# Graph layer and expert routing: preparation and sort in one block, the edge walk reordered in beats, shorter rings of gathered rows

### Which function is being tuned?

```python
xn = _layernorm(x)
q, k, v = ((xn @ W + b).reshape(n, 8, 32) for W, b in ((Wq, bq), (Wk, bk), (Wv, bv)))
logits = einsum('ehd,ehd->eh', q[dst], k[src]) / sqrt(32)
seg_max = segment_max(logits, dst, n)
expv = exp(logits - seg_max[dst])
agg = segment_sum(expv / segment_sum(expv, dst, n)[dst] * v[src], dst, n)
h = gelu(agg + (xn @ Wskip + bskip))
x = x + layernorm(xn + h) * gamma + beta
# second layer, on x2 = _layernorm(x)
h = x2 @ W_gat                                   # 4 heads x 4 experts
e = leaky_relu(a_src[src] + a_dst[dst], 0.2)
alpha = softmax of e over the edges into each node
scores = mean over heads of layernorm(segment_sum(h[src] * alpha, dst) + b_gat)
w = softmax of the two largest scores
out = x + sum over those experts of w * (gelu(x2 @ W1 + b1) @ W2 + b2)
```

### What was edited?

The three blocks of the preparation become one. Normalising and emptying the projection's PSUM move from VectorE to ScalarE and GpSimd (biases enter as a matmul), TensorE makes 14 node tiles before the sort's first flip and two or three between later ones, and x is stored tile by tile. In the walk each beat works on different steps at once: the product of step s + 4, the maximum of step s, the message of step s - 1, the sums of step s - 2. The running maxima are kept in bf16 and raised in place; the rise is subtracted first, and ScalarE clips it and takes its exponent. ScalarE also makes the offsets and issues the loads of queries and resets. Gathers run over groups instead of steps, written out one by one, into a ring of eight groups that SyncE releases. In the routing the ring of gathered rows has eight groups instead of 32. Removed lines stand in the kernel above.

```diff
-AHEAD = 4
-LOADS = RUN + LOOP - 1
+OHR = 9
+PS = 4
+KVR = 8
+LEAD = 2
+RLEAD = 0
...
-RING = 32
+RING = 8
...
+        X_PARTS = ((0, 7), (7, 28), (28, NW))
+        BETWEEN = (14, 3, 2, 3, 2, 3, 2, 3, 2, 3, 2, 3, 2, 3, 2)
...
+        def order(tile, flip):
+            w = 0
+            for f, n in enumerate(BETWEEN):
+                for _ in range(n):
+                    tile(w)
+                    w += 1
+                flip(f)
+            assert w == NW
...
+                for w in range(NW):
+                    rows = slice(w * P, (w + 1) * P)
+                    sp.wait_ge(ok["kv"], w + 1)
+                    sp.dma_start(k.kv_d[rows, :], kv[w % PS][:, :]).then_inc(kv_stored[w % PS], 16)
+                    sp.wait_ge(ok["skip"], w + 1)
+                    sp.dma_start(k.xs_d[rows, 0:2 * D], xs[w % LOOP][:, :]).then_inc(xs_stored[w % LOOP], 16)
+                    sp.wait_ge(ok["lo"], w + 1)
+                    sp.dma_start(k.q3_d[rows, :], q3[w % PS][:, :]).then_inc(q3_stored[w % PS], 16)
+                    for g, (a, b) in enumerate(X_PARTS):
+                        if w == a:
+                            sp.wait_ge(x_in[g], 32 if g == 2 else 16)
+                    sp.dma_start(k.xs_d[rows, 2 * D:3 * D], x_sb[:, w, :]).then_inc(ok["kept"], 16)
...
+                    act.copy(q3[s][:, 0:D], qs_ps[p][:, 0:D]).then_inc(ok["hi"], 1)
+                    act.copy(qf[p][:, :], qs_ps[p][:, 0:D]).then_inc(ok["qf"], 1)
+                    act.copy(kv[s][:, :], kv_ps[p][:, :]).then_inc(ok["kv"], 1)
+                    act.copy(xs[w % LOOP][:, D:2 * D], qs_ps[p][:, D:2 * D]).then_inc(ok["skip"], 1)
...
+                for n in range(NG):
+                    if n >= 4:
+                        pool.wait_ge(kv_landed[n % 4], 16 * G * (n // 4))
+                        pool.sem_inc(ok["ring_seen"], 1)
+                    if n >= KVR:
+                        pool.wait_ge(ok["used"], n - KVR + 1)
+                    for t in range(n * G, (n + 1) * G):
+                        pool.indirect_dma_start(out=KV[:, t % (KVR * G), :], out_offset=None, in_=k.kv_d,
+                                                in_offset=bass.IndirectOffsetOnAxis(ap=k.src_i[:, t:t + 1], axis=0)
+                                                ).then_inc(kv_landed[n % 4], 16)
...
+                for n in range(NG):
+                    if KVR <= n + LEAD < NG:
+                        old = n + LEAD - KVR
+                        end = sp.value_load(k.last_tab[0:1, old:old + 1], min_val=1, max_val=RUN)
+                        sp.wait_ge(ok["msg"], end)
+                        sp.sem_inc(ok["used"], 1)
+                    sp.wait_ge(kv_landed[n % 4], 16 * G * (n // 4 + 1))
+                    sp.sem_inc(ok["tiles"], G)
...
+                def rise(s):
+                    v.wait_ge(ok["tile_max"], s.v + 1)
+                    if there(s + (-1)):
+                        v.wait_ge(ok["m_all"], s.v)
+                    v.tensor_tensor(m_rise[ring(s, 2)][:, :], tile_max[:, :], node_max(s), ALU.subtract).then_inc(ok["m_rise"], 1)
+                def raise_max(s):
+                    v.wait_ge(ok["m_rise"], s.v + 1)
+                    v.tensor_tensor(node_max(s), node_max(s), tile_max[:, :], ALU.max).then_inc(ok["m_all"], 1)
...
+                def body(s, last):
+                    if there(s + 1):
+                        segment_max(s + 1)
+                    if there(s + 2):
+                        scan(s + 2)
+                    if there(s):
+                        tile_maxima(s)
+                    if there(s + (-1)):
+                        difference(s + (-1))
+                    if there(s):
+                        rise(s)
+                    if there(s + (-2)):
+                        add_sums(s + (-2))
+                    if there(s):
+                        raise_max(s)
+                    if there(s + (-1)):
+                        message(s + (-1))
+                    product(s + 4)
+                    if there(s + (-1)):
+                        scale_sums(s + (-1))
+                    logits(s + 4)
+                    if there(s) and not last:
+                        window(s + 1)
+                        group(s + 5)
...
+                def offsets(s):
+                    g = load(act, k.g_tab, s, NT - G)
+                    act.activation(off[s.slot][:, :], k.dst_f[:, bass.ds(g, G)], ACT.Identity, scale=-1.0,
+                                   bias=k.wbase[:, bass.ds(s.v, 1)]).then_inc(ok["off"], 1)
...
+                def fetch(s):
+                    w = load(act, k.w_tab, s, NW - 1)
+                    if there(s + (-LOOP)):
+                        act.wait_ge(ok["running"], s.v - (LOOP - 1))
+                        act.sem_inc(ok["resets_seen"], 1)
+                    act.dma_start(q3[s.slot][:, :], k.q3_d[bass.ds(w * P, P), :]).then_inc(window_landed[s.slot], 16)
                     g = load(act, k.g_tab, s, NT - G)
-                    act.copy(idx[s.slot][:, :], k.src_i[:, bass.ds(g, G)]).then_inc(ok["idx"], 1)
+                    act.dma_start(reset[s.slot][:, :], k.reset_d[bass.ds(g, G), :, :].rearrange("t h p -> (t h) p")
...
+                def body(s, last):
+                    if there(s + (-1)):
+                        weights(s + (-1))
+                    if there(s):
+                        act.wait_ge(ok["m_rise"], s.v + 1)
+                        act.activation(m_step[:, :], m_rise[ring(s, 2)][:, :], ACT.Relu).then_inc(ok["m_step"], 1)
+                    if there(s + (-1)):
+                        wide(s + (-1))
+                    if there(s):
+                        act.wait_ge(ok["m_step"], s.v + 1)
+                        act.activation(fac[ring(s, 2)][:, :], m_step[:, :], ACT.Exp, scale=-SCALE).then_inc(ok["fac"], 1)
+                    if there(s + 7):
+                        one_hot(s + 7)
+                    if there(s + 6):
+                        turn_copy(s + 6)
+                    if there(s + 7):
+                        fetch(s + 7)
+                    offsets(s + 8)
...
+                def body(s, last):
+                    if there(s + 3):
+                        turn_logits(s + 3)
+                    if there(s):
+                        references(s)
+                    if there(s + 1):
+                        maxima(s + 1, load(pe, k.g_tab, s + 1, NT - G))
+                    if there(s + 5):
+                        queries(s + 5)
+                    if there(s + (-1)):
                         sums(s + (-1))
-                    g = load(pe, k.g_tab, s + 1, NT - G)
...
-                sums(Step((RUN - 1) // LOOP, 0))
+                    turn(s + 7)
+                    if there(s) and not last:
+                        window(s + 1)
...
+                    if RING <= n + RLEAD < RNG:
+                        old = n + RLEAD - RING
+                        end = sp.value_load(k.rlast_tab[0:1, old:old + 1], min_val=1, max_val=RSTEPS)
+                        sp.wait_ge(ok["val"], end)
+                        sp.sem_inc(ok["used"], 1)
                     sp.wait_ge(gathered[n % 4], 16 * RG * (n // 4 + 1))
                     sp.sem_inc(ok["tiles"], RG)
-                    if RING <= n + 1 < RNG:
-                        end = sp.value_load(k.rlast_tab[0:1, n + 1 - RING:n + 2 - RING], min_val=1, max_val=RSTEPS)
-                        sp.wait_ge(ok["val"], end)
-                        sp.sem_inc(ok["used"], 1)
...
-            k.m_all = sb(walk, "m_all", [P, NW, HEADS], F32)
-            edge_tables(nc, k, src, dst)
-            sort_edges(nc, k, edge_index)
-            project(nc, k, x, (Wk, Wv, Wq, Wskip), (bk, bv, bq, bskip))
+            k.last_tab = sb(walk, "last_tab", [1, NG], I32)
+            k.m_all = sb(walk, "m_all", [P, NW, HEADS], BF16)
+            prepare(nc, k, x, (Wk, Wv, Wq, Wskip), (bk, bv, bq, bskip), src, dst, edge_index)
             attend(nc, k)
```

More of the change, by code:

```diff
@@ L91, in bc, with prepare @@
     return ap.broadcast_to(shape)
-def edge_tables(nc, k, src, dst):
+def prepare(nc, k, x, wts, biases, src, dst, edge_index):
     with ExitStack() as ctx:
         sb = lambda n, s, d: ctx.enter_context(nc.sbuf_tensor(n, s, d))
[L98 to L210, removed]
@@ L213, in sort_edges @@
-def sort_edges(nc, k, edge_index):
-    with ExitStack() as ctx:
-        sb = lambda n, s, d: ctx.enter_context(nc.sbuf_tensor(n, s, d))
-        ends = sb("so_ends", [P, 2, RT], I32)
+        ps = lambda n, s, d: ctx.enter_context(nc.psum_tensor(n, s, d))
+        x_sb = k.acc[:, :, 0:D]
+        ones = sb("pp_ones", [P, P], F32)
+        threshold = sb("pp_threshold", [P, 1], F32)
+        part = sb("pp_part", [P, 1], F32)
+        steps = sb("pp_steps", [P, NS], F32)
+        eps = sb("pp_eps", [P, 1], F32)
@@ L223, in sort_edges @@
+        gstep = sb("et_gstep", [P, NS], F32)
+        lasts = sb("et_lasts", [1, NG], F32)
+        r_ends = sb("so_ends", [P, 2, RT], I32)
```

(158 more changed lines are left out.)

684 lines of the change are left out of this document (311 added, 373 removed).

### What does the profiler show before the change?

One profiled execution on the slowest core, in us unless ns is written; L12 is line 12 of the kernel. 1 busy time (PEld: TensorE's weight loads), 2 busy tenths in 40 slices (PEclk: granted clock), 3 DMA queues, 4 the chain that ended last, 5 costly groups with the idle time before them and its releaser, 6 DMA issues. The chain is left out here.

```text
span 6363.7 us, 105090 instructions
## 1 busy us (share of the span) xinstructions
PE 3810.5 (60%) x26410; PEld 2735.6 (43%) x26411; DVE 3859.6 (61%) x11116; ACT 2263.9 (36%) x5357; POOL 2755.5 (43%) x2821
## 2 busy tenths in 40 slices
PE   1176666666667666666766666642214777777770
PEld 0133555554545555555555555532102444444450
DVE  7776666666666666666666666667102555555567
ACT  0002444444444444444444444431001444444440
POOL 0002444454445444444444454420675666666400
PEclk5587888888788888787788888865556999999995
DMA  2055555555555555555555555552110111111206
GB/s 60 26 200 177 152 152 152 159 160 152 150 154 160 156 157 151 152 152 158 151 157 152 150 160 152 152 182 83 8 8 12 28 25 28 25 29 25 27 24 243
DMA packets 383894, 732.32 MB, mean 115 GB/s; under 512 B 72786, under 2 KB 243162, under 8 KB 383322
## 3 DMA queue, kind: packets, MB, share of 16 engines
q0 software_dynamic: 174848, 476.23, 26.9%
q1 hardware_dynamic: 182490, 223.57, 10.7%
q10 hardware_dynamic: 25984, 25.69, 1.3%
HBM read 637.67 MB, written 87.58 MB: 114 GB/s over the span
## 5 line engine op out<-in xcount | busy, mean ns | idle before, releaser
L653 POOL DMA_INDIRECT KV<-kv_d,idx x1776 | 1759.8, 991 | 2403.0 <-DVE msg L758 1316.8
L1218 POOL DMA_INDIRECT re_src<-src_tab_d,rsrc x1024 | 992.2, 969 | 559.6 <-issue 291.5
L856 PE MATMUL agg_ps<-msg,oh 128*128 128x264 f32 x3512 | 1154.0, 484 | 0.0
L692 DVE TENSOR_TENSOR prod<-KV,Q 128x1024 f32<-128x1024 f32 x441 | 536.8, 1217 | 552.1 <-remote 414.1
L856 PEld LDWEIGHTS agg_ps<-msg,oh 128*128 128x128 f32 x3512 | 790.0, 237 | 169.2
L833 PE MATMUL Q<-q,ohT 128*128 128x256 bf16 x5304 | 779.4, 306 | 0.0
L801 ACT COPY ohT<-ohT_ps 128x512 bf16<-128x512 bf16 x443 | 259.2, 585 | 1405.8 <-remote 989.3
L833 PEld LDWEIGHTS Q<-q,ohT 128*128 128x128 bf16 x5304 | 567.1, 111 | 103.6 <-issue 0.2
L790 ACT ACTIVATE square<-iota_b,off 128x128 bf16<-128x128 bf16 x1772 | 559.6, 387 | 20.4 <-DVE off L686 11.6
L863 PE MATMUL small_ps<-m_new,ohT 128*128 128x8 bf16 x1756 | 114.8, 171 | 751.3 <-DVE m_new L738 561.6
L758 DVE TENSOR_TENSOR msg<-KV,msg 128x1024 f32<-128x1024 f32 x439 | 533.3, 1215 | 15.2 <-ACT msg L808 14.2
(11 more groups left out here) (253 smaller groups left out, 6456.6 us busy)
## 6 DMA issues: line engine op xcount, KB each, us to landing
q<-q_d SPq DMA_DIRECT2D x444, 192.0 KB
KV<-kv_d,idx POOLq DMA_INDIRECT x1776
y_d<-ex_y ACTq DMA_DIRECT2D x56, 448.0 KB
rg_ye<-y_d SPq DMA_DIRECT2D x7, 3584.0 KB, 11.7
nu_xs<-xs_d SPq DMA_DIRECT2D x7, 2688.0 KB, 11.7
re_src<-src_tab_d,rsrc POOLq DMA_INDIRECT x1024
kv_d<-kv SPq DMA_DIRECT2D x49, 256.0 KB, 2.0
xs_d<-xs SPq DMA_DIRECT2D x49, 256.0 KB, 2.2
```

The costliest lines, as they stand in the source:

```text
L653: pool.indirect_dma_start(out=KV[s.slot][:, t, :], out_offset=None, in_=k.kv_d, in_offset=bass.IndirectOffsetOnAxis(ap=idx[s.slot][:, t:t ...
L692: v.tensor_tensor(prod[:, :, :], KV[s.slot][:, :, 0:D], Q[s.offset % 2][:, :, :], ALU.mult).then_inc(ok["prod"], 1)
L856: m = pe.matmul(agg_ps[:, 0:HEADS * HW], oh32[s.offset % 2][:, t, :], msg[s.offset % 2][:, t, :, :].rearrange("p h e -> p (h e)"), start=( ...
L1218: pool.indirect_dma_start(out=gs[:, t % (RING * RG), :], out_offset=None, in_=k.src_tab_d, in_offset=bass.IndirectOffsetOnAxis(ap=k.rsrc[: ...
```

### How fast was the old version?

| stretch of the trace, us | PE busy | DVE busy | ACT busy | POOL busy | granted clock | DMA share |
|---|---|---|---|---|---|---|
| 0 to 100 (tables, start of the sort) | 11.40 | 73.25 | 1.30 | 2.96 | 0.65 | 0.32 |
| 200 to 300 (sort) | 16.02 | 81.91 | 5.17 | 0.00 | 0.50 | 0.00 |
| 300 to 350 (end of the sort, loads of x) | 1.95 | 18.51 | 1.28 | 0.00 | 0.50 | 0.86 |
| 500 to 550 (end of the projection) | 42.21 | 35.45 | 4.15 | 0.13 | 0.95 | 0.51 |
| 3000 to 4000 (edge walk) | 668.29 | 636.95 | 422.23 | 481.20 | 0.81 | 0.52 |
| 4550 to 4600 (routing walk, its beginning) | 7.06 | 0.00 | 1.27 | 37.75 | 0.50 | 0.11 |

### What did the forecast say?

Stalls passed on by the walk's tight order were taken to cost 1,320 us, VectorE's sort to set the preparation's end. 6355 - 190 - 680 - 20 = 5465 us, leaned down to 5430, range 5000 to 5870.

### Faster or slower?

The kernel now needs 9.4% less time.

The changed kernel takes 5754.35 us, the median of 8 executions (5743.95 to 5758.44); beside them the kernel before took 6352.25 us (6338.33 to 6359.03). The ratio is 0.906, with a 95% interval of 0.905 to 0.9071. The profiled execution has a span of 5749.0 us, against 6363.7 us.

The account below looks back on a forecast made before the run.

Parts of the forecast that it names:

- Preparation: Sort and projection: interleaving the projection's 49 tiles with the sort, evacuations on ScalarE, takes off 190 us.
- Edge walk: Edge loop: spreading the tight order over several beats cuts a step from 8.26 to 6.7 us, 680 us saved.
- The split: Edge walk: of 8.26 us a step, undisturbed steps take 5.18 us and about 3 us is stall.
- the base: Edge walk: a step's undisturbed time, 5.18 us, on which the remaining half of the stall was added.
- the halving: Edge walk: spreading the order over beats halves the stall of about 3 us; 439 x 1.55 = 680 us saved.
- VectorE's work: Edge walk: the change drops 0.3 us of VectorE work a step.
- The rival: Edge walk: near-unbroken gathers stall engines, ScalarE's longer step limits at 9 us; about 6475 us; slower given 0.06.
- Routing: Routing: ring of 8 groups shortens the undisturbed gathers at the start, 20 us gained; later rate unchanged, 12.3 us for eight.

### Why was the prediction right in its total and wrong in the walk?

**The main cause of the walk's time.** After the change a beat of the edge walk (one pass of its loop) is a ring through GpSimd. Four gathers take 4 x 1.25 less the last gap of 0.30, 4.69 us; TensorE's sums are seen as finished only in the pause behind them (all 334 waits of more than 2 us for them ended in such a pause), 1.05 us after the last has ended; VectorE adds the sums and then forms the message, 1.64 us; the message lets SyncE free one of the ring's eight groups, for which GpSimd waits, and 0.30 us later the next four gathers start: 4.69 + 1.05 + 1.64 + 0.30 = 7.68 us, and 302 of 438 beats last 7.5 to 8 us. That this sum closes proves nothing, as the 1.05 us is read off the same beat; what shows the ring is the beat with fewer gathers. Where only three of the four were issued, the sum is 6.43 us, as was expected ahead of that run, and the usual beat measured 6.40; with only two the ring (5.18) is shorter than the rest of the beat, which measured 5.46 us with two gathers and with one. With all gathers but rows of 128 bytes, a sixteenth of the columns, the mean beat stayed 7.59 us (7.60). TensorE's granted clock rose beside it, 0.85 with four gathers, 0.89 with three and 0.97 with two; but the addition started about 1 us behind the last gather at 0.85 and at 0.89 alike, and the ring's other terms are durations of GpSimd, VectorE and SyncE. One thing doesn't fit in: with the raise of the maximum moved ahead of the addition, on another chip, only 103 of 438 beats lasted 7.5 to 8 us and the mean was 7.14. So the order of VectorE's instructions has a part in holding the beats in this ring; how is open, and the message ahead of the addition, as in the old order, was not tried.

**The total.** 5430 us was forecast and 5754 measured: about 600 us faster than before, where some 925 were forecast. The direction and the preparation held, the walk was overrated by some 400 us, and an underrated routing gave 143 us of it back. That the total came out inside the forecast's range (5000 to 5870) is in part luck: with the 20 us forecast for the routing in place of the 163 measured, it would have been about 5897 us.

**Preparation: right.** The forecast took off 190 us, because the projection ran alone behind a sort that left TensorE and ScalarE mostly idle; measured are 186.7 us (first gather of the walk at 549.9, then at 363.2 us). With both in one block TensorE is busy 91 and VectorE 84 of 100 us.

**Edge walk: the failed step.** The forecast split the old step of 8.26 us into 5.2 us of undisturbed work and 3 us of loss, and held that spreading the order over several beats would halve the loss: 6.7 us a beat, 680 us saved. Measured are 7.60 us a beat, and 284 us saved from the first message to the last (3611.4 to 3327.0). Both terms were mis-sized. Without the hold-up, with only one of a group's four gathers issued, a beat of the new order measured 5.78 us on average, where the old order had 5.27 and the forecast 5.2; and the hold-up fell from 2.98 to 1.82 us, less than half of it gone, where the forecast left 1.5. 5.78 + 1.82 = 7.60; the 0.9 us over the forecast, 439 times, is 395 us. The split itself was sound: old loss 2.98, old base 5.27. What failed is, first, that the base would stay, the larger part with 0.6 us: with one gather VectorE was idle 118 of 1000 us in the new order, 50 of them ahead of the addition and 50 ahead of the segment maximum, and 30 in the old. Second, the halving: the forecast held that the engines lose time separately and that a looser order stops passing it on, but the loss came with the gathers. The new order adds the sums ahead of the message that frees gathered rows (the old one behind it), and so ties the next gathers to the sums that the gathers hold up.

**VectorE's work: hardly there.** 0.3 us less a step was claimed. Over the whole walk VectorE is busy 5.25 us a step before and 5.11 a beat after. With one gather a step it is busy 969.89 us in 190 steps before and 881.86 us in 173 beats after, 5.10 us in both.

**The rival: the right culprit, another mechanism.** The strongest way to slower was that gathers run nearly without a pause, stall the others, and make a longer ScalarE step the limit at 9 us. The stalls do come with the gathers. But GpSimd does not run without pause: it is busy 439 of 1000 us and waits 456 us for released groups. ScalarE, busy 484 of 1000 us, isn't the limit, and the beat got shorter than the old step.

**Routing: mis-sized.** 20 us were forecast and 162.6 measured (1758.1 to 1595.5 us). In the kernel before, 256 gathers run unbroken at the start, 10.0 us for eight, and meanwhile the other engines hardly advance; the rows gathered there are used up only 207 us after the last gather. With eight groups the unbroken run is 64 gathers, and the last use follows the last gather by 9.5 us, while the last gather itself starts 35 us later in the routing (1586.0 us in, before 1550.7). The rate afterwards is unchanged as forecast (12.3 us for eight, the median of both kernels). The forecast saw the run at the start but not that its cost returns whole at the end. The ring of eight alone, put into the kernel before on another chip, gave a ratio of 0.9829 (0.9687 to 0.9972) and a routing of 1702 us; with 32 groups that chip took 1761 for the routing, and with the whole change 1684 and 1724. There the ring gives all of the routing's gain, some 59 us. That it gives all of the larger gain on the other chips (eight groups took 1584 to 1624 us there) was not tried.

### What carries over to other kernels?

Where GpSimd gathers row by row, count how often it issues and not what it moves, and ask in which pause of it TensorE's results are seen: here four gathers a beat cost 1.8 to 3.0 us more than one, and two cost no more than one. If the release of a buffer hangs on work that the gathers hold up, gathers and work take turns instead of overlapping; test that by leaving out one gather and looking whether the beat falls by that one issue. A long ring that lets GpSimd run ahead unbroken is not free: what the others lose meanwhile comes back at the end of the stage.

### What did the runs show of the hardware?

**Beside GpSimd's gathers TensorE's completions come late.** From the modelled end of a beat's last matmul of the sums to its semaphore event in the trace the mean is 1.1 us after the change (1.1 with narrow rows too), 0.5 with three gathers, and 0.01 with two or one. (Up to 3% of the beats, for which the trace has no event of their own, are left out.) During the unbroken run at the start of the old routing, TensorE's timeline shows one matmul per 2.80 us, none of them waiting for data that the trace names:

```profile
4575.68 0.58 PE L1424 MATMUL ex_y_ps<-ex_w,ex_hid 128*112 128x256 f32 x1 [2.22 <-issue]
4578.48 0.59 PE L1424 MATMUL ex_y_ps<-ex_w,ex_hid 128*112 128x256 f32 x1 [2.23 <-issue]
4581.27 0.58 PE L1424 MATMUL ex_y_ps<-ex_w,ex_hid 128*112 128x256 f32 x1 [2.20 <-issue]
```

Why gathers hold TensorE up is open; it doesn't depend on bytes. The Trainium skill (SBUF — State Buffer, section "SBUF: two separate sides") says that TensorE's and ScalarE's ports never wait on anyone, so by that page this is no contention for SBUF's ports; no run here shows what it is.

**GpSimd's tensor operations lengthen VectorE's.** The preparation after has GpSimd work beside the sort. VectorE's compare operation, 0.69 us by itself (all 136 of each line in the kernel before took 0.68 to 0.69), takes 1.10 to 1.15 us beside it, in the timeline of the kernel after:

```profile
333.50 0.69 DVE L299 TENSOR_TENSOR so_key<-so_key 128x512 f32<-128x512 f32 x1
334.71 0.67 POOL L271 TENSOR_TENSOR pr_resid<-pr_qf,pr_q 128x256 f32<-128x256 f32 x1 [2.39 <-ACT pr_qf L553]
334.82 1.10 DVE L299 TENSOR_TENSOR so_key<-so_key 128x512 f32<-128x512 f32 x1
335.34 1.11 POOL L275 TENSOR_TENSOR pr_q<-pr_resid,pr_q 128x256 bf16<-128x256 f32 x1
335.85 1.15 DVE L300 TENSOR_TENSOR so_key<-so_key 128x512 f32<-128x512 f32 x1
```

Over the sort's 335 operations on its keys the excess over their medians is 36 us (2 us before). The Trainium skill, same page and section, says that a VectorE operation with two inputs in SBUF and a GpSimd operation that reads SBUF take turns at a shared pair of ports; the trace agrees in kind: 0.69 us became 1.10 and 1.15 us.
